# Channel mixing with stacked high and low halves, in 64-column matmuls

**Profile.** How to read it: one execution, slowest core, us unless ns; L and a number is a source line. 1 busy time by engine, 2 the same in 40 slices (tenths; PEclk the granted TensorE clock), 3 DMA queues, 4 the chain that set the end, 5 groups by cost and what they waited for, 6 DMA issues and landing times.

```text
span 140.9 us, 2478 instructions; the slowest of 8 cores (136.6 to 140.9 us)
## 1 busy us (share of the span) xinstructions
PE 133.7 (95%) x988; PEld 79.5 (56%) x988; DVE 88.1 (62%) x179; ACT 49.7 (35%) x83; POOL 19.6 (14%) x33
## 2 busy tenths in 40 slices
PE   6917999999999999999999999999999999999993
PEld 2417985555657463754646455646464646464562
DVE  0405499967788798995798679674852453335021
ACT  3305479877323814430390860401230012101000
POOL 0003588900002002020200120200020000000000
PEclk9985699999999999999999999999999999999999
DMA  4899978999999999808570247362116120003022
GB/s 122 192 271 322 325 271 214 265 302 295 282 364 309 309 296 309 187 2 151 165 133 5 55 94 152 29 121 98 55 19 130 51 105 0 0 4 145 0 79 74
DMA packets 7499, 22.21 MB, mean 158 GB/s; under 512 B 928, under 2 KB 1312, under 8 KB 7488
## 3 DMA queue, kind: packets, MB, share of 16 engines
q1 hardware_dynamic: 5760, 17.12, 37.7%
q0 software_dynamic: 1296, 4.33, 16.5%
q10 hardware_dynamic: 432, 0.60, 2.0%
HBM read 19.96 MB, written 2.10 MB: 157 GB/s over the span
## 4 chain that ended last, share of the span: by engine, by line
PE 90%; DMA 7%; SPq 0%; ACT 0%; DVE 0%; issue 0%
PE acc L803 59%; PE mix L859 9%; PE gat L797 8%; PE acc L827 7%; DMA toep<-conv_w_dram 7%; PE mix L876 4%; PE mix L921 1%; PE acc L887 1%; PE gat L837 1%; SPq L266 0%; ACT band L440 0%; PE gat L912 0%; DVE res L636 0%; PE mix L905 0%; PE gat L914 0%
## 5 line engine op out<-in xcount | busy, mean ns | idle before, releaser
L803 PE MATMUL acc<-w,ah 128*128 128x512 f16 (+2 forms) x272 | 68.2, 367 | 0.0
L803 PE MATMUL acc<-w,al 128*128 128x512 f16 (+2 forms) x136 | 40.1, 366 | 0.0
L803 PEld LDWEIGHTS acc<-w,ah 128*128 128x128 f16 x272 | 24.5, 98 | 22.4 <-issue 0.8
L503 DVE SCALAR_TENSOR_TENSOR w<-stage,w 128x1160 f16<-128x1160 f32 (+1 forms) x16 | 21.5, 1367 | 1.3 <-ACT w L364 1.3
L379 ACT ACTIVATE ah<-act 128x512 f16<-128x512 f32 x16 | 9.6, 630 | 32.2 <-DVE act L536 20.0
L803 PEld LDWEIGHTS acc<-w,al 128*128 128x128 f16 x136 | 12.7, 98 | 12.7
L364 ACT ACTIVATE w<-stage 128x1160 f16<-128x1160 f32 (+1 forms) x16 | 17.9, 1159 | 0.0
L859 PE MATMUL mix<-band,xp 128*128 128x128 f16 x192 | 13.8, 241 | 3.7 <-ACT band L440 3.7
L797 PE MATMUL gat<-w,ah 128*128 128x136 f16 (+1 forms) x128 | 16.2, 223 | 0.0
L859 PEld LDWEIGHTS mix<-band,xp 128*128 128x128 f16 x192 | 13.2, 111 | 4.4 <-ACT band L440 3.9
L797 PEld LDWEIGHTS gat<-w,ah 128*128 128x128 f16 x128 | 10.9, 98 | 4.8
(11 more groups left out here) (103 smaller groups left out, 132.9 us busy)
## 6 DMA issues: line engine op xcount, KB each, us to landing
stage<-w_l_dram SPq DMA_DIRECT2D x8, 580.5 KB, 10.2
stage<-w_l_dram SPq DMA_DIRECT2D x8, 580.0 KB, 11.8
res<-b_l_dram POOLq DMA_DIRECT2D x8, 512.0 KB, 6.0
res<-x_dram SPq DMA_DIRECT2D x4, 512.0 KB, 13.7
out_dram<-res SPq DMA_DIRECT2D x7, 256.0 KB, 2.5
xc<-x_conv_dram SPq DMA_DIRECT2D x6, 258.0 KB, 9.8
stage<-lora_b_dram SPq DMA_DIRECT2D x2, 512.0 KB, 5.3
xc<-x_conv_dram ACTq DMA_DIRECT2D x2, 258.0 KB, 6.3
```

The costliest lines, as they stand in the source:

```text
L503: return nc.vector.scalar_tensor_tensor(out=dst, in0=full, scalar=scale, in1=high, op0=ALU.mult, op1=ALU.subtract).then_inc(done, 1)
L803: nc.tensor.matmul(sums(n, c0, c1), operand(n, a, k), w[:, k, b, c0:c1], start=(k == 0 and i == 0), stop=False)
```

**Starting point.**

- time, median of 3 runs: 143.07 us (142.61 to 143.26)
- span of the profiled execution, slowest core: 140.9 us
- spans of the 8 cores: 136.6 to 140.9 us
- granted TensorE clock, mean of a core: 0.976 to 1.000
- TensorE busy: 133.7 us (95%), 988 matmuls
- VectorE, ScalarE, GpSimd busy: 88.1, 49.7, 19.6 us
- share of TensorE in the chain that ended last: 90%
- mixing (line 876) in that chain: 4%
- `x1_high` on ScalarE: 4 x 1.04 us, the last from 98.6 us
- `x1_low` on VectorE: 4 x 1.22 us, from 59.8, 75.5, 86.6 and 100.7 us
- `mixed_high`, `mixed_low`: 2 x 0.41 us each, the last ends at 71.6 us

**Reference program.**

```python
# x: (64 batches, 64 channels, 1024)
x = x + L0_ffn(L0_cond(x, cond))

att = softmax(mlp(cond))                                  # (64, 8)
agg_w = einsum('bk,koi->boi', att, weight[..., 0])        # one 64x64 matrix per batch
agg_b = att @ bias_k
y = einsum('boi,bih->boh', agg_w, x) + agg_b[:, :, None]  # the channel mixing
x = x + L1_ffn(y)
```

**Change tried.** The high and the low half of x are put into one tensor `x1s`, for each batch of a tile with its own plane: for batch `e` the high half lies on that batch's 64 partitions and the low half on the other 64. The finished mixing matrices are copied to both partition halves, so that one matmul over 128 partitions forms (high + low) of x times one half of the matrix. Each column block and batch then takes two matmuls of 64 columns. `x1_high` becomes two instructions of 64 partitions, and `x1_low` moves from VectorE to GpSimd, also as two. The zero blocks and their memsets go. The product low x low, which the kernel before leaves out, is now included.

```diff
-        aggh = sb("aggh", [P, TILES, P], F16)
-        aggl = sb("aggl", [P, TILES, P], F16)
+        aggh = sb("aggh", [P, TILES, 2, CH], F16)
+        aggl = sb("aggl", [P, TILES, 2, CH], F16)
...
-        x1h = sb("x1h", [P, TILES, L], F16)
-        x1l = sb("x1l", [P, TILES, L], F16)
+        x1s = sb("x1s", [P, TILES, 2, L], F16)
...
+        def batch_rows(e):
+            return slice(e * CH, (e + 1) * CH)
...
-            nc.gpsimd.memset(aggh[:, :, :], 0.0).then_inc(s_agg0, 1)
-            nc.gpsimd.memset(aggl[:, :, :], 0.0).then_inc(s_agg0, 1)
...
+            def x1_low(t):
+                for e in range(2):
+                    pool.wait_ge(s_x1h, 2 * t + e + 1)
+                    rows, other = batch_rows(e), batch_rows(1 - e)
+                    nc.gpsimd.tensor_tensor(x1s[other, t, e, :], res[rows, t, :], x1s[rows, t, e, :],
+                                            ALU.subtract).then_inc(s_x1l, 1)
+
             def bias1(t):
-                pool.wait_ge(s_x1h, t + 1)
-                pool.wait_ge(s_x1l, t + 1)
+                x1_low(t)
+                pool.wait_ge(s_x1l, 2 * t + 2)
...
             def x1_high(t):
                 act.wait_ge(s_xb[t], 16)
-                nc.scalar.activation(x1h[:, t, :], res[:, t, :], ACT.Copy).then_inc(s_x1h, 1)
+                for e in range(2):
+                    rows = batch_rows(e)
+                    nc.scalar.activation(x1s[rows, t, e, :], res[rows, t, :], ACT.Copy).then_inc(s_x1h, 1)
...
             def mixed_high():
                 act.wait_ge(s_agg, 1)
-                act.wait_ge(s_agg0, 2)
                 for e in range(2):
-                    nc.scalar.activation(aggh[e * CH:(e + 1) * CH, :, e * CH:(e + 1) * CH],
-                                         agg[e * CH:(e + 1) * CH, :, :], ACT.Copy, scale=S_AGG)\
-                        .then_inc(s_aggh, 1)
+                    for to in (e, 1 - e):
+                        nc.scalar.activation(aggh[batch_rows(to), :, e, :], agg[batch_rows(e), :, :], ACT.Copy,
+                                             scale=S_AGG).then_inc(s_aggh, 1)
...
-            def x1_low(t):
-                dve.wait_ge(s_x1h, t + 1)
-                nc.vector.tensor_tensor(x1l[:, t, :], res[:, t, :], x1h[:, t, :], ALU.subtract).then_inc(s_x1l, 1)
...
             def mixed_low():
-                dve.wait_ge(s_aggh, 2)
                 for e in range(2):
-                    low(aggl[e * CH:(e + 1) * CH, :, e * CH:(e + 1) * CH], agg[e * CH:(e + 1) * CH, :, :],
-                        aggh[e * CH:(e + 1) * CH, :, e * CH:(e + 1) * CH], S_AGG, s_aggl)
+                    dve.wait_ge(s_aggh, 2 * e + 1)
+                    for to in (e, 1 - e):
+                        low(aggl[batch_rows(to), :, e, :], agg[batch_rows(e), :, :], aggh[batch_rows(e), :, e, :],
+                            S_AGG, s_aggl)
...
             def mix_channels(n):
                 t = tile_of(n)
-                pe.wait_ge(s_x1h, t + 1)
-                pe.wait_ge(s_x1l, t + 1)
+                pe.wait_ge(s_x1h, 2 * t + 2)
+                pe.wait_ge(s_x1l, 2 * t + 2)
                 if t == 0:
-                    pe.wait_ge(s_aggl, 2)
+                    pe.wait_ge(s_aggh, 4)
+                    pe.wait_ge(s_aggl, 4)
                 for h in range(2):
                     pe.wait_ge(s_lift, 2 * (n - 1) + h + 1)
                     for j in range(h * KT // 2, (h + 1) * KT // 2):
-                        for i, (a, b) in enumerate(SPLITS):
-                            m = nc.tensor.matmul(mix[:, j * P:(j + 1) * P], (x1h, x1l)[a][:, t, j * P:(j + 1) * P],
-                                                 (aggh, aggl)[b][:, t, :], start=(i == 0), stop=(i == 2))
+                        for e in range(2):
+                            c0 = j * P + e * CH
+                            for i, part in enumerate((aggh, aggl)):
+                                m = nc.tensor.matmul(mix[:, c0:c0 + CH], x1s[:, t, e, j * P:(j + 1) * P],
+                                                     part[:, t, e, :], start=(i == 0), stop=(i == 1))
                     m.then_inc(s_fill, 1)
```

More of the change, by code:

```diff
@@ L126, in adaln_ffn @@
         res = sb("res", [P, TILES, L])
-        x1h = sb("x1h", [P, TILES, L], F16)
-        x1l = sb("x1l", [P, TILES, L], F16)
-        warm = x1l[:, TILES - 1, 0:HALF]
+        x1s = sb("x1s", [P, TILES, 2, L], F16)
+        warm = x1s[:, TILES - 1, 1, 0:HALF]
         act32 = sb("act32", [P, KT, P])
@@ L168, in adaln_ffn @@
         s_tie = sem("s_tie")
-        s_agg0 = sem("s_agg0")
         s_nthr = sem("s_nthr")
@@ L759, in _ @@
                             split_low(p)
-                    if n <= TILES + 1:
-                        x1_low(n - 2)
                     if n + 1 < STEPS:
```

**Predicted.** TensorE was taken as the bound where the change acts: mixings of 128 x 30 ns, 3.8 us instead of 5.36, gain 1.5 us, all else beside the path, giving 141.6 us, range 141.0 to 142.9.

**After the run.** The edit cost 0.51% of the run time.

The changed kernel took 143.68 us against 142.99 us for the kernel before, medians of 20 runs each; ratio 1.0051, 95% interval 1.0030 to 1.0071. In a second series it was 143.74 against 142.94 us, ratio 1.0075 (1.0043 to 1.0106).

A forecast was written before the change was run, and what follows sets the result against it.

The forecast's parts named there:

- The spacing of 64-column matmuls: In the four channel mixings on TensorE: 28 to 36 ns, likeliest 30, so 3.8 us instead of 5.36, gaining 1.5 us.
- The way to a slower time that it named: In the mixings: weight loads no faster than 56 ns apiece, mixings 7.2 us, time 144.9 us; chance of slower 0.14.
- The length of GpSimd's work: Low halves of x on GpSimd: two instructions of 1,024 take about 4.5 us per tile, instead of 1.22 on VectorE.
- The last tile's low half: On GpSimd: there at about 104 us, while that tile's mixing starts at 117.4 us.
- The copies of the matrices: On ScalarE and VectorE: additional copies cost about 0.8 us each and end some 3 us before the first mixing.
- The rest lies beside the path: GpSimd's low halves, ScalarE's doubled conversion (2.1 us) and the additional matrix copies: off the chain of waits, no time added.

The follow-up runs named there:

- the last two runs: The changed kernel unaltered, 143.74 us, and the changed kernel with GpSimd's low halves of tiles 1 and 2 begun later, 141.41 us, on one chip.

**Why the prediction was wrong.**

The forecast was a gain of 1.5 us; measured was a loss of 0.7 us. The main cause of the measured outcome: in step 3 of the eight, GpSimd's new subtraction (the low half of x of tile 1) lay over VectorE's split of the next step's input (`al`, its low half). Both read their operands from SBUF, and VectorE was shut out until GpSimd's instruction was done. TensorE, which needs what VectorE makes next, the low half of the expert weights (`hwl`), stood still for 2.0 us, on every core. That is more than the 1.64 us that the shorter mixings gained. With the same work and GpSimd's subtractions of two tiles begun later, the kernel took 141.41 us against 142.94 us for the kernel before and 143.74 us for the changed one, all on one chip. And with the matmuls of 128 columns put back and everything else of the change left in, TensorE still waited 1.8 us on the cores at full clock, and at equal clock a core took 143.9 us against 142.2 us for the kernel before.

- **The spacing of 64-column matmuls was right.** The prediction took 30 ns, 3.8 us for all four mixings; measured were 0.93 / 32 = 29 ns and 3.7 us. That agrees with its inference from the weight-load records (98 ns for 128 columns, 86 ns for 8, so mostly a fixed delay), but the number itself was an estimate between rows: the other row it named, 65 ns between two 8-column float32 matmuls, did not carry over, and why those are slower was not tried. The Trainium skill, "TensorE: Matmul & The Clock Gate", section "Back-to-back issue gap", gives N / 2.4 + 2.5 ns for one matmul by itself at the full clock, by estimate 29.2 ns at 64 columns; the trace agrees, though there a weight load stands in front of each. For a stream of such pairs that section of the Trainium skill gives a wider spacing, about 81 ns at 128 columns; the trace does not agree, with 56 ns at 128 columns and 29 ns at 64.
- **The way to a slower time that it named did not occur.** It feared weight loads that could not follow each other faster than 56 ns; they followed at 29 ns.
- **The length of GpSimd's work was right.** About 4.5 us per tile were estimated; an undisturbed pair took 4.33 us. The last tile's low half was there at 101.49 + 4.33 = 105.8 us, 13 us ahead of its mixing. The copies of the matrices also ended in time.
- **The step that failed: "The rest lies beside the path".** The prediction put the move of the low halves to GpSimd off the critical path and asked only whether each product of GpSimd, ScalarE and VectorE would be ready in time, and not what the longer GpSimd instructions do to VectorE while they run. The price set at nothing was 2.0 us of waiting, with 0.14 us more at the next step's transposition. In the trace the second of the two `al` instructions took 2.62 us instead of 0.69; a VectorE instruction of one element took 1.83 us instead of 0.16, while instructions with an operand in PSUM kept their length. Cutting GpSimd's instructions to an eighth brought the pair of `al` instructions from 3.23 to 1.69 us, and TensorE's wait to 0.5 us on the cores at full clock, though GpSimd was busy for longer; making the low halves on VectorE, with the doubled copies left in, brought the pair to 1.29 us and the wait to none.
- The Trainium skill has the rule for this in "SBUF — State Buffer", section "Who interferes with whom": a VectorE instruction with two SBUF inputs contends with a GpSimd instruction that reads SBUF, and the ports they share are an exclusive lock. The trace agrees, and shows the lock held for a whole instruction, in both directions: GpSimd's pair took 5.80 and 6.39 us where VectorE was splitting weights, instead of 4.33. By this rule, laid over the order of the work before, the meeting in step 3 could have been foreseen. In the kernel before only 0.3 us lay between the end of `hwl` and the start of the experts' matmuls that use it (80.09 and 80.39 us).

Of the changed kernel's loss in the second series, 1.1 us by the ratio, the cores' spans show 0.6 us (140.1 against 139.5 us at equal clock). The rest lies outside the span. The time was 2.1 to 2.2 us above the longest span in every run of the changed kernel and of the one with the matmuls of 128 columns put back. It was 1.7 to 1.9 us above in every run of the kernel before and of the three with GpSimd's subtractions begun later, cut short or made on VectorE. So this part, too, goes with the long subtractions left where the change put them; what it is was not tried.

**What to carry to other kernels.**

Before work that reads SBUF moves to GpSimd, look in the order of the work for VectorE instructions with two SBUF operands that would lie under it and that another engine waits for. Put the GpSimd work where VectorE's work has slack (here that took the whole wait of 2.0 us away), or cut it into short instructions (here that left 0.5 us). Halving the columns of a stream of float16 matmuls halved its time here down to 64 columns, with a weight load for each. After a change to one engine, look for the first place where the chain of waits leaves the engine that it stayed on before.

**What the runs showed of the hardware.**

A single VectorE instruction of one element per partition took 1.83 us because GpSimd had begun a subtraction 0.3 us earlier: what counts is the whole instruction of the other engine, not the size of one's own.

On one chip the granted clock fell in the middle of the span, and not on all cores: in the kernel with short GpSimd instructions it was 0.81 on cores 0 to 5 and 1.00 on cores 6 and 7 from 78 to 82 us. The row of the slowest core there (tenths of full speed, 40 slices):

```profile
PEclk9996998888999999999998899989999999999999
```

and of the kernel with GpSimd later, on the chip of the last two runs:

```profile
PEclk9997799999999999999999999999999999999999
```

On the chip whose clock fell the three kernels with the wait gone or shortened had a mean granted clock of 0.952 to 0.956 over all cores and runs, the kernel before 0.963. They were 0.5 to 1.4 us faster at equal clock, and in the time little of that was left: 145.87 to 146.74 against 146.20 us. Whether the fuller use of TensorE lowered the clock was not tested; on the other chip the kernel without the wait had the same 0.988 on most cores as the kernel before, and its gain showed whole.
